# Edge convolution: attribute transpose and first radial layer padded from 32 to 128 rows and columns

**Trace summary.** One profiled execution on the slowest core, in us unless ns is written; L12 is line 12 of the kernel. 1 busy time (PEld: TensorE's weight loads), 2 busy tenths in 40 slices (PEclk: granted clock), 3 DMA queues, 4 the chain that ended last, 5 costly groups with the idle time before them and its releaser, 6 DMA issues. The chain is left out here.

```text
span 6410.5 us, 107139 instructions
## 1 busy us (share of the span) xinstructions
PE 5069.7 (79%) x25172; PEld 3747.6 (58%) x25173; DVE 3568.5 (56%) x11709; ACT 1545.0 (24%) x4849; POOL 2787.8 (43%) x2834
## 2 busy tenths in 40 slices
PE   6999389999949999758785777657774995566699
PEld 3666267777737777545553555445552664555477
DVE  7565457777651111448785777757778664244311
ACT  0333147777722222410001000100000333100222
POOL 0777235555200000067763777277750772576000
PEclk9999869999959999677776776767775555555699
DMA  2000222222100000244442444244430003111000
GB/s 68 6 6 6 28 60 71 72 72 72 41 14 7 13 13 7 96 129 122 129 107 81 129 128 121 58 128 126 128 86 5 1 1 68 29 34 27 14 14 20
DMA packets 302819, 374.40 MB, mean 58 GB/s; under 512 B 167486, under 2 KB 235380, under 8 KB 295796
## 3 DMA queue, kind: packets, MB, share of 16 engines
q0 software_dynamic: 118912, 244.83, 15.3%
q1 hardware_dynamic: 183668, 127.01, 6.7%
HBM read 322.01 MB, written 49.62 MB: 58 GB/s over the span
## 5 line engine op out<-in xcount | busy, mean ns | idle before, releaser
L1423 POOL DMA_INDIRECT att_ring<-gat_table,att_idx x1344 | 1355.3, 1008 | 1551.6 <-ACT att_idx L1432 1143.0
L1660 PE MATMUL att_sum_ps<-att_ring,att_pick 128*128 128x260 f32 x2688 | 980.3, 527 | 214.8 <-DVE att_ring L1551 210.7
L1660 PEld LDWEIGHTS att_sum_ps<-att_ring,att_pick 128*128 128x128 f32 x2688 | 666.0, 260 | 407.5 <-DVE gats_acc L1560 177.6
L1560 DVE TENSOR_TENSOR gats_acc<-gats_acc,att_sum_ps 128x260 f32 x1344 | 563.2, 419 | 113.5 <-PE att_sum_ps L1660 89.8
L819 POOL DMA_INDIRECT eqe_got<-table,eqe_idx x448 | 423.8, 946 | 395.5 <-ACT eqe_idx L895 283.3
L1551 DVE TENSOR_TENSOR att_ring<-att_ring 128x256 f32<-128x256 f32 x1344 | 561.4, 418 | 1.3
L902 ACT ACTIVATE eqe_spick<-eqe_pick,recs_rec 128x128 f32<-128x128 f32 x1792 | 546.2, 388 | 44.9 <-PE eqe_sum_ps L957 44.9
L1207 PE MATMUL moee_h_ps<-moe_xnT,moee_w 128*128 128x320 f32 x1920 | 531.1, 436 | 19.8 <-DMA moee_w<-in_L_ffn_W 15.1
L1222 PE MATMUL moee_y_ps<-moee_w,moee_h 128*128 128x256 f32 x2400 | 525.8, 379 | 0.0
L1222 PEld LDWEIGHTS moee_y_ps<-moee_w,moee_h 128*128 128x128 f32 x2400 | 456.0, 190 | 67.1
L528 POOL DMA_INDIRECT gnn_sorted<-sortg_rec_out,sortg_place_i x420 | 410.1, 977 | 148.1 <-issue 119.0
(11 more groups left out here) (515 smaller groups left out, 7843.5 us busy)
## 6 DMA issues: line engine op xcount, KB each, us to landing
att_od<-oht_dst SPq DMA_DIRECT2D x42, 1024.0 KB
att_ring<-gat_table,att_idx POOLq DMA_INDIRECT x1344, 2.8
oht_dst<-ohtg_oh SPq DMA_DIRECT2D x112, 128.0 KB, 1.7
moee_w<-in_L_ffn_W SPq DMA_DIRECT2D x24, 512.0 KB, 4.6
oht_dst<-ohtr_oh SPq DMA_DIRECT2D x80, 128.0 KB, 1.7
attr_od<-oht_dst SPq DMA_DIRECT2D x10, 1024.0 KB
gat_table<-gatn_row SPq DMA_DIRECT2D x75, 130.0 KB, 1.9
eqe_got<-table,eqe_idx POOLq DMA_INDIRECT x448
```

Source lines behind the costliest of these rows:

```text
L1423: nc.gpsimd.indirect_dma_start(ring[:, k * F:(k + 1) * F], None, table, bass.IndirectOffsetOnAxis(ap=idx[h][:, q * G + t:q * G + t + 1], a ...
L1560: nc.vector.tensor_tensor(dst, dst, sum_ps[t][:, 0:F], ALU.add).then_inc(added, 1)
L1660: nc.tensor.matmul(sum_ps[t][:, 0:F], pick[q % 2][:, t * P:(t + 1) * P], half[h][:, k], start=True, stop=True).then_inc(summed, 1)
```

**Old kernel.**

| | before |
|---|---|
| median of three runs | 6411.93 us |
| profiled execution, time | 6412.26 us |
| its span in the trace | 6410.5 us |
| TensorE busy, whole span | 5069.7 us (79%) |
| VectorE busy, whole span | 3568.5 us (56%) |
| ScalarE busy, whole span | 1545.0 us (24%) |
| 1200 to 1400 us, TensorE busy / granted clock | 193.51 us / 1.00 |
| 1200 to 1400 us, VectorE busy | 154.47 us |
| 1200 to 1400 us, ScalarE busy | 152.40 us |
| 1650 to 1750 us, granted clock | 0.91 |

**Reference program.**

```python
hid = jax.nn.silu(edge_length_embedded @ fc_w0 / np.sqrt(NB))   # (edges, 8) @ (8, 64)
w = hid @ fc_w1 / np.sqrt(RN)                                   # (edges, 64) @ (64, 256)
wA, wB, wC, wD = (w[:, :MUL], w[:, MUL:2 * MUL], w[:, 2 * MUL:3 * MUL], w[:, 3 * MUL:])
xs0 = h0[edge_src]
xs1 = h1[edge_src]
...
mid0 = jnp.concatenate([midA, midD], axis=1)
mid1 = jnp.concatenate([midB, midC], axis=1)
y0 = jax.ops.segment_sum(mid0, edge_dst, num_segments=Nn) * inv_nb
y1 = jax.ops.segment_sum(mid1.reshape(mid1.shape[0], -1), edge_dst, ...) * inv_nb
```

**Change tried.** The attribute tile becomes 128 x 128 with columns 32 to 127 zero, the transpose and its copy become 128 x 128, and the weight of the first radial layer gets 128 rows, of which 32 to 127 are zero. The two attribute tiles are cleared once by GpSimd; the weight loads, VectorE and now ScalarE too wait for five clears instead of three.

```diff
-            fc0 = M.sb("fc0", [G * 8, G * MUL])
+            fc0 = M.sb("fc0", [P, G * MUL])
...
-            attr = [M.sb(f"attr{s}", [P, G * 8]) for s in range(2)]
-            attrT = M.sb("attrT", [G * 8, P])
+            attr = [M.sb(f"attr{s}", [P, P]) for s in range(2)]
+            attrT = M.sb("attrT", [P, P])
...
-                    sp.wait_ge(cleared, 3)
+                    sp.wait_ge(cleared, 5)
...
+                    for t in attr:
+                        nc.gpsimd.memset(t[:, :], 0.0).then_inc(cleared, 1)
...
-                    dve.wait_ge(cleared, 3)
+                    dve.wait_ge(cleared, 5)
...
                 def _(act):
+                    act.wait_ge(cleared, 5)
+
...
-                            nc.scalar.activation(attr[s % 2][:, :].rearrange("p (t f) -> p t f", t=G),
+                            nc.scalar.activation(attr[s % 2][:, 0:G * 8].rearrange("p (t f) -> p t f", t=G),
...
-                            nc.scalar.activation(attrT[:, :], small_ps[0:G * 8, 0:P], ACT.Copy).then_inc(copied, 1)
+                            nc.scalar.activation(attrT[:, :], small_ps[:, 0:P], ACT.Copy).then_inc(copied, 1)
...
-                            nc.tensor.transpose(small_ps[0:G * 8, 0:P], attr[s % 2][:, :],
+                            nc.tensor.transpose(small_ps[:, 0:P], attr[s % 2][:, :],
```

**Estimate beforehand.** The prediction took TensorE to bound the edge convolution: 0.30 us saved in 84 of 112 groups makes 25 us, the start adds about 0, giving 6386 us, range 6374 to 6398.

**Effect.** Run time stayed within half a per cent, down by 0.36%.

The kernel got faster: 6397.42 us (median of ten runs, 6382.64 to 6405.86) against 6419.75 us for the kernel before in the same rounds (6411.74 to 6426.40). The ratio is 0.9964, 95% interval 0.9952 to 0.9975, so about 22 us, between 16 and 31. The profiled execution took 6384.76 us, its span is 6383.0 us against 6410.5 before.

The account below looks back on a forecast made before the run.

Parts of the forecast that it names:

- That TensorE sets the pace there: Edge convolution, 900 to 1560 us: TensorE busy almost throughout, VectorE and ScalarE some three quarters; a group takes 6.98 us.
- That one group in four keeps nothing: Loop's edge: TensorE already waits 1.08 us for VectorE's accumulation behind the transpose; the wait grows by what the passes lose.
- That in the other three groups VectorE's accumulation, ready about half a microsecond early, would not take over: Third tile's sum, other groups: the accumulation it waits for ends about half a microsecond early, so 0.30 us is kept.
- That most of the loss lies in the radial layer's four passes of 32 rows, 0.63 instead of 0.45 us, the rest in a gap ahead of them: Between second and third tile's sums: 1.53 us becomes 1.23 at 128x128 pace, 0.30 us goes, mostly in the radial layer.
- That ScalarE's new wait for the clearing, at the start, costs nothing: Stage start: first gathers held until the clearing ends at 880.38, then end about when the weights have landed; about 0.
- That the fuller array could lower the clock: Edge stage: clock drops to 0.91, a group takes 7.34 us, the kernel about 6450 us; chance of slower 0.04.

**Why the prediction held, and which of its steps failed.**

The main cause: TensorE lost about 0.3 us in each group on entering and leaving the mode of 32 rows (a matmul whose held operand has 32 rows, between others of 128), and with the radial layer at 128 rows it no longer does. Padding the radial layer alone shortened the edge loop's stage from 843.8 to 818.2 us, the whole change to 818.1; padding the transpose alone brought nothing (847.6). The 25.7 us of the whole change are nearly all of the 27.5 us between the two profiled executions; in the medians 6419.75 us became 6397.42.

- **That TensorE sets the pace there.** It held. A group went from 6.98 to 6.67 us, the same 0.31 us by which the stretch around radial layer and transpose shrank (1.53 to 1.22); 0.30 had been forecast, from the pace of 128x128 passes elsewhere in the group.
- **That one group in four keeps nothing.** It held. At the loop's edge the wait for VectorE's accumulation rose from 1.08 to 1.38 us. The sum of 84 x 0.30 = 25 us met 25.7 us in the stage, the difference of two traces.
- **That in the other three groups VectorE's accumulation, ready about half a microsecond early, would not take over.** It held. It ended 0.66 us before the sum that needs it (1203.28 to 1203.94) and after the change still 0.35 us before (1219.97 to 1220.32).
- **That most of the loss lies in the radial layer's four passes of 32 rows, 0.63 instead of 0.45 us, the rest in a gap ahead of them.** The size of the loss was right; as a reading of its cause, passes that run slower, this failed. The passes start 0.11 us apart in either mode. With 32 rows the first weight load came late, partly in the gap and partly in the 0.63 us, and the exit was slow: about 0.19 us lost going in, 0.09 going out, 0.02 after the transpose. With the 32-row matmuls done twice in the kernel before, four more passes took 0.44 us, 0.11 each, and the stage 37.3 us more; by the failed reading it would have been some 53 us.
- **That ScalarE's new wait for the clearing, at the start, costs nothing.** It held. The first message comes 26.9 us after the clearing of the accumulator begins, 27.3 before, and still waits for the radial weights that TensorE computes.
- **That the fuller array could lower the clock**, the way to slower. It did not: the granted clock is 1.00 from 900 us to the loop's end at 1686 after the change, the upper of TensorE's two levels (2.4 GHz), as it was before. The 0.91 that the estimate of about 6450 us took for the stage was not the stage's: in the kernel before the clock was 1.00 up to the loop's end at 1713 us and 0.77 from there to 1750.
- **The time.** 6386 us was forecast from 6411.93; 6397.42 was measured, inside 6374 to 6398 by 0.6 us, and five of the ten runs lay above 6398: that part is luck. In the paired runs the kernel before stood at 6419.75, not 6411.93, so the forecast ratio of 0.9960 is nearer to the measured 0.9964 than the two times are.

The Trainium skill, in "TensorEngine Tiling (Array Packing)", section Key Properties, says that "Changing tiling mode (not just tile) drains the TensorE". What the traces show fits that for the rows: 0.31 us per group for going into 32 rows and back out. For the columns it differs, if the shape in the trace is that mode: with the radial layer alone padded, the transpose at 128*32 between work at 128*128 follows and is followed at 0.11 us, so there the measurement decides. In "TensorE: Matmul & The Clock Gate", section LDWEIGHTS (loading the stationary operand), a weight load's time goes by its columns and not by its rows. The traces nearly agree for the rows, with 192 ns for a load of 128x128 and 185 for 32x128; for the columns only in direction, as 128x32, a quarter of them, took 95.

**What to carry to other kernels.**

In this loop, which TensorE paces, a small matmul with fewer rows than its neighbours cost a fixed amount at its borders, about 0.3 us per visit, with four passes as with eight; padding its contraction (the rows that are summed over) to 128 with zeros removed that, and since a pass of 128 rows took as long as one of 32 it cost nothing on TensorE. Fewer columns in the held operand did not need padding, and 64 rows were no better than 32. In another kernel, look for such a late weight load in the trace first. Before counting on the sum, count the visits behind which another engine is waited for: they give the gain back as waiting.

**What the runs showed of the hardware that was not expected.**

- Weights were not loaded ahead across a change of rows: the radial layer's first load began 0.01 us after the start of the preceding pass in the 128-row kernel, 0.20 us after it with 32 rows.
- The shape 128*32 between shapes 128*128 cost nothing (0.11 us to and from it), the shapes 32*128 and 64*128 cost alike (1.57 and 1.56 us from the second tile's sum to the third's, both with the transpose padded).
- Padding the transpose while the 32 rows remain made the group 0.04 us longer: behind the 32 rows its weights load only at its own start, and that load grew from 0.10 to 0.14 us.
